# Cross attention of a two-layer perceiver: nine heads summed off ScalarE, three value chunks projected inside the loop, the FFN's entry turned and copied at once

## The chip, the cores and the metric

The program runs on one core of a Trainium2 chip. The metric is device time in microseconds (us) of one execution. Before the change the median of three runs is 215.18 us (215.16 to 215.62).

## The reference

The model is a chain of six residual blocks on `x` (2 batches of 128 rows of 128 numbers), each of them `x = x + block(layernorm(x))`. Blocks 1 to 3 are a plain attention over the context (2 batches of 2048 rows), a self attention with 16 heads, and a linear layer on numbers rounded to a 6-bit grid. Block 4 is the one that the change is about, blocks 5 and 6 are a linear attention and a mixture of 32 experts. Block 4 has 16 heads of 8 numbers each, and its softmax runs over the 128 *queries*, not over the keys:

```python
q = (queries @ Wq + bq).reshape(N, L, H, D)        # L = 128 rows of x
k = (keys @ Wk + bk).reshape(N, S, H, D)           # S = 2048 rows of the context
v = (values @ Wv + bv).reshape(N, S, H, D)
sm = jnp.einsum('nlhd,nshd->nlhs', q, k) / math.sqrt(D)
sm = jax.nn.softmax(sm, axis=1)                    # over the queries
attn = jnp.einsum('nlhs,nshd->nlhd', sm, v).reshape(N, L, H * D)
return attn @ Wo + bo
```

So for each key and head there is a maximum and a sum over the 128 queries, and the reciprocal of the sum can be put on that key's row of values.

## The kernel before, in words

Five engines run lists of instructions of their own, each strictly in the order in which it is written, and wait for one another on semaphores (`wait_ge`). Nothing schedules at run time: the order in the source is the order on the engine.

**The loop of block 4.** A tile `t` is 128 keys; there are 32 tiles, 16 for each batch. The 16 heads are four groups of four; group `k` of all (`k = 4t` to `4t + 3`) is one PSUM bank of 128 keys x 4 heads x 128 queries. For each `k`: TensorE makes the scores (`scores`, L1341), VectorE takes the maximum per key and head (`maxima`, L935), TensorE subtracts it in place (`shift`, L1348), and ScalarE takes the exponential into SBUF. For even `k` that is one wide instruction (`exps`, L689), and the sums are made elsewhere: GpSimd adds halves (L529) and quarters (L536) of those 8 heads, VectorE reduces the rest (`sums`, L940). For odd `k` it is four narrow instructions, one per head (`exps_heads`, L698), each of which also gives its sum; the profile shows a second record after each, ACTIVATION_READ_ACCUMULATOR. VectorE takes the reciprocal of all 16 sums (L951), GpSimd scales the tile's values with it (`scale_values`, L522), and TensorE multiplies the exponentials with these (`apply`, L1362), three tiles later (`ALAG`). Six banks serve the scores: `scores(k)` waits until the exponential of `k - 6` is done. In tile `t` TensorE's order is `shift(4t)`, `scores(4t+3)`, `shift(4t+1)`, `scores(4t+4)`, `apply(t-3)`, `scores(4t+5)`, `shift(4t+2)`, `scores(4t+6)`, `shift(4t+3)`.

**The values.** They are projected in 8 chunks of four tiles (`values(k)`, L1089: four matmuls of 128x128, each two records in the profile), copied out of PSUM by ScalarE (`v_copy(k)`, L570, which raises `v_rows_ready`) and given their bias by GpSimd (`bias_values(k)`, L501). All eight are projected and copied ahead of the loop or as it starts.

**The entry.** Between block 3's rounding and the loop lies a chain: TensorE turns the rounded rows (L1294), ScalarE copies them (L650), TensorE multiplies them (L1303), VectorE takes the statistics of the sum (L762, L763), GpSimd makes `rstd` (L438), VectorE normalises (L774), TensorE turns (L1075), ScalarE copies (L552), TensorE makes the queries (L1319), and ScalarE, VectorE and GpSimd split and spread them (L661, L924, L929, L666, L510). The last keys are finished in the same stretch: `keys_rest(7)` on TensorE (L1083), `k_lo_act(7)` on ScalarE (L565). GpSimd's list there reads `bias_values(0)`, then the two `rstd` of layer norm 3, then `bias_values(1)`.

## Time and profile before

| | |
|---|---|
| median of three runs | 215.18 us |
| the profiled execution | 215.5 us, its span 213.7 us |
| PE (TensorE matmul) busy | 206.2 us, 96% |
| DVE (VectorE) busy | 164.5 us, 77% |
| ACT (ScalarE) busy | 152.1 us, 71% |
| POOL (GpSimd) busy | 112.3 us, 53% |
| granted TensorE clock | 1.00 over the span |
| first wide exponential of the loop | starts at 66.15 us |
| last record of the loop's exponentials | starts at 163.60 us |

Three things help in reading it. Busy time is the union of records, and records of one engine overlap: an instruction's record runs to the moment when its result is acknowledged, while the next has begun. So an engine's true pace is read from the distance between the ends, or the starts, of like instructions, not from their durations. The chain of waits is followed back from the last instruction, from each to what released it. And the loop takes nearly half of the span, at about 3.04 us for a tile, so a tenth of a microsecond per tile is 3 us.

### The profile page before, as it was taken

The numbers are of one execution on the slowest core, as the hardware profiler recorded it, in microseconds if no ns is written. First come the engines' busy times: TensorE is split into PE (matmuls) and PEld (weight loads), VectorE is DVE, ScalarE is ACT, GpSimd is POOL, SyncE is SP. The second block draws the span as 40 slices with busy tenths as digits, with TensorE's granted clock in tenths as the row PEclk, the third lists the DMA queues.
The fourth block names the chain that finished last, engine by engine and source line by source line (L and its number), as shares of the span: only waits on it lengthen the run. The fifth ranks groups of instructions, "written<-read, shape, count | busy, mean of one in ns | idle before, by whom it ended". The sixth has DMA issues, their size and how long they took to land.

```text
span 213.7 us, 5201 instructions
## 1 busy us (share of the span) xinstructions
PE 206.2 (96%) x1680; PEld 141.6 (66%) x1680; DVE 164.5 (77%) x378; ACT 152.1 (71%) x683; POOL 112.3 (53%) x168
## 2 busy tenths in 40 slices
PE   7999999999899899999999999999999999999995
PEld 6568973674896465566556556655666668778984
DVE  3385858569379989999999999999996476654754
ACT  2356166529689999999999999999997155375320
POOL 4770036300567689889897768787776160100000
PEclk9999999999999999999999999999999999999999
DMA  5945009955910354598799532421000000006910
GB/s 118 364 115 124 7 1 255 206 136 159 288 48 20 87 130 102 126 207 160 179 163 252 135 100 78 117 67 41 2 2 3 0 3 0 3 6 174 192 29 25
DMA packets 38488, 22.58 MB, mean 106 GB/s; under 512 B 4889, under 2 KB 37310, under 8 KB 38334
## 3 DMA queue, kind: packets, MB, share of 16 engines
q1 hardware_dynamic: 38318, 22.20, 42.7%
q8 instruction: 13, 0.21, 0.5%
q14 instruction: 13, 0.11, 0.2%
q10 hardware_dynamic: 144, 0.07, 0.1%
HBM read 17.63 MB, written 4.36 MB: 103 GB/s over the span
## 4 chain that ended last, share of the span: by engine, by line
PE 61%; ACT 20%; DMA 8%; issue 5%; DVE 2%; SPq 2%; POOL 1%; ACTq 0%; DVEq 0%
ACT arena L698 13%; PE PS L1341 10%; PE PS L1362 8%; PE PS L1348 7%; DMA big<-wscr 5%; ACT arena L689 4%; PE PS L1246 4%; PE PS L1146 3%; PE PS L1111 3%; PE PS L1089 3%; PE PS L1078 3%; PE PS L1506 2%; DMA cx<-in_ctx_dram 2%; PE PS L1432 2%; PE PS L1194 2%
## 5 line engine op out<-in xcount | busy, mean ns | idle before, releaser
L935 DVE TENSOR_REDUCE mD<-PS 128x4 fp32r<-128x512 f32 x128 | 82.8, 672 | 3.8 <-PE PS L1341 2.3
L698 ACT ACTIVATE arena<-PS 128x128 f32<-128x128 f32 x256 | 78.3, 461 | 0.0
L698 ACT ACTIVATION_READ_ACCUMULATOR arena<-PS 128x1 f32 x256 | 73.8, 394 | 0.0
L1341 PE MATMUL PS<-qst,kst 128*128 128x512 f32 x128 | 54.9, 433 | 1.2 <-ACT arena L698 1.0
L689 ACT ACTIVATE arena<-PS 128x512 f32<-128x512 f32 x64 | 49.0, 766 | 0.4 <-PE PS L1348 0.4
L529 POOL TENSOR_TENSOR half<-arena 128x512 f32<-128x512 f32 x31 | 39.8, 1283 | 13.7 <-ACT arena L689 13.4
L1348 PE MATMUL PS<-mD,minus_r 128*128 128x512 f32 x128 | 43.9, 382 | 0.3 <-DVE mD L935 0.3
L1341 PEld LDWEIGHTS PS<-qst,kst 128*128 128x128 f32 x128 | 23.8, 187 | 22.7 <-issue 8.9
L1362 PE MATMUL PS<-arena,vs 128*32 128x256 f32 x512 | 34.1, 385 | 0.1
L1348 PEld LDWEIGHTS PS<-mD,minus_r 128*128 128x128 f32 x128 | 24.0, 188 | 4.7 <-DVE mD L935 1.8
L438 POOL TENSOR_TENSOR rstd<-mv,mhalf 128x1 f32<-128x1 f32 x12 | 6.5, 552 | 34.9 <-DVE mv L763 34.8
L536 POOL TENSOR_TENSOR quart<-half 128x256 f32<-128x256 f32 x31 | 22.6, 730 | 0.1
L1362 PEld LDWEIGHTS PS<-arena,vs 128*32 128x32 f32 x512 | 13.4, 109 | 14.0 <-issue 7.5
L522 POOL TENSOR_TENSOR vs<-big,rz 128x128 f32<-128x128 f32 x32 | 13.1, 408 | 5.2 <-DVE rz L951 3.1
L738 ACT ACTIVATE arena<-PS,vcol 128x256 f32<-128x256 f32 (+1 forms) x17 | 8.1, 474 | 8.4 <-PE PS L1497 8.3
L501 POOL TENSOR_TENSOR big<-big,rowb 128x512 f32<-128x512 f32 x8 | 10.2, 1281 | 7.0 <-ACT big L570 7.0
L940 DVE TENSOR_REDUCE z<-quart 128x8 f32<-128x256 f32 x31 | 12.7, 410 | 0.3 <-POOL quart L536 0.3
L1032 DVE SCALAR_TENSOR_TENSOR arena<-PS,vcol,arena 128x256 f32<-128x256 f32 (+1 forms) x17 | 8.2, 483 | 5.2 <-ACT arena L738 5.2
L484 POOL TENSOR_TENSOR vm<-v,onesm 128x128 f32<-128x128 f32 x16 | 6.7, 457 | 6.5 <-DVE v L990 3.3
L1496 PE MATMUL PS<-xnT,cxT 128*128 128x256 f32 x32 | 9.7, 386 | 0.0
L1497 PE MATMUL PS<-xnT,cxT 128*128 128x256 f32 x32 | 9.5, 379 | 0.0
L1506 PE MATMUL PS<-wd,arena 128*128 128x128 f32 x64 | 8.9, 281 | 0.1
(216 smaller groups left out, 328.5 us busy)
## 6 DMA issues: line engine op xcount, KB each, us to landing
kst<-kscr SPq DMA_DIRECT2D x64, 128.0 KB, 3.0
kscr<-khi SPq DMA_DIRECT2D x8, 256.0 KB, 3.4
kscr<-arena SPq DMA_DIRECT2D x8, 256.0 KB, 3.6
big<-wscr SPq DMA_DIRECT2D x2, 640.0 KB, 9.5
cx<-in_ctx_dram SPq DMA_DIRECT2D x4, 256.0 KB, 4.6
cx<-in_ctx_dram SPq DMA_DIRECT2D x1, 1024.0 KB, 7.1
big<-wscr SPq DMA_DIRECT2D x2, 256.0 KB, 4.4
wxq<-in_L_xattn_Wq_dram SPq DMA_DIRECT2D x4, 64.0 KB, 4.0
```

Source lines behind the costliest of these rows:

```text
L501: nc.gpsimd.tensor_tensor(rows, rows, rowb[:, RB_XV:RB_XV + 1, :].broadcast_to([128, 4, D]), ALU.add).then_inc(v_biased_ready, 1)
L522: nc.gpsimd.tensor_tensor(vs[:, t % TSLOTS, :, :].rearrange("p g (h d) -> p (g h) d", h=GH), vx[:, t // NT, t % NT, :].rearrange("p (h d) ...
L529: nc.gpsimd.tensor_tensor(half[:, t % 2, :, :, :], ex[:, t % TSLOTS, 0:G:2, :, 0:T // 2], ex[:, t % TSLOTS, 0:G:2, :, T // 2:T], ALU.add). ...
L536: nc.gpsimd.tensor_tensor(quart[:, t % TSLOTS, :, :, :], half[:, t % 2, :, :, 0:T // 4], half[:, t % 2, :, :, T // 4:T // 2], ALU.add).the ...
L689: nc.scalar.activation(ex[:, t % TSLOTS, k % G, :, :].rearrange("p h t -> p (h t)"), PS[:, k % SBANKS, :], ACT.Exp, scale=SCALE).then_inc( ...
L698: last = nc.scalar.activation(ex[:, t % TSLOTS, k % G, h, :], PS[:, k % SBANKS, T * h:T * h + T], ACT.Exp, scale=SCALE, accum_out=z[:, t % ...
L935: v.tensor_reduce(mD[:, k % MSLOTS, :], PS[:, k % SBANKS, :].rearrange("p (h t) -> p h t", h=GH), AX.X, ALU.max).then_inc(d_max_ready, 1)
L940: v.tensor_reduce(z[:, t % TSLOTS, 0:G:2, :], quart[:, t % TSLOTS, :, :, :], AX.X, ALU.add).then_inc(d_sums_ready, 1)
L1341: mm(PS[:, k % SBANKS, :], kst[:, t // 2 % KPAIRS, G * (t % 2) + g, :], qst[:, t // NT, g, :, :].rearrange("p h t -> p (h t)"), start=True ...
L1348: mm(PS[:, k % SBANKS, :], minus_r[:, :], mD[:, k % MSLOTS, :, None].broadcast_to([128, GH, T]), start=False, stop=True, skip_group_check= ...
L1362: last = mm(PS[32 * g:32 * g + 32, heads_bank(t // NT, part), 2 * T * part:2 * T * part + 2 * T], vs[:, t % TSLOTS, g, :], ex[:, t % TSLOT ...
L1506: last = mm(PS[:, 6 + b, 0:D], hidden[:, n, T * b:T * b + T] if n else hidden[0:I + E, 0, T * b:T * b + T], wd[:, n - 1, :] if n else wds[ ...
```

## The change

It has four parts.

1. *Nine heads summed off ScalarE.* The groups are taken in the order `GROUP = [0, 2, 1, 3]`, so that the wide exponentials hold heads 0 to 7 and the narrow ones heads 8 to 15. Head 8 loses its sum on ScalarE (`SUMMED = 9`): one ACTIVATION_READ_ACCUMULATOR less per tile. GpSimd's halves and quarters and VectorE's reduction are 9 heads wide, not 8 (128x576 for 128x512, 128x288 for 128x256).
2. *Value chunks 5, 6 and 7 inside the loop.* One matmul of 128x128 (`values_piece`) stands behind `apply` in each of the tiles 1 to 12; the three copies stand on ScalarE behind the exponentials of tiles 5, 9 and 13, in the middle of each. All three chunks use bank 7, so that a chunk's first piece waits for the copy of the chunk ahead.
3. *The entry turned and copied at once.* Only half of value chunk 0 stands ahead of TensorE's turn of the rounded rows; `keys_rest(7)` and the rest of chunk 0 stand behind the multiply. The copy is VectorE's.
4. *Value chunks in waits.* The other early chunks are dealt anew into the places where TensorE waits (chunks 2 beside the turns, 3 and 4 behind the queries), and their copies likewise on ScalarE. GpSimd's order is as it was, with `bias_values` at tiles 3, 7, 11, 15 for 3, 6, 9, 12. SyncE loads the expert weights two pairs of tiles later, and the first of them waits for the last value copy.

```diff
+GROUP = [0, 2, 1, 3]
+SUMMED = 9
-V_BIAS_TILES = [3, 6, 9, 12]
-V_BANK = [4, 5, 6, 4, 5, 4, 6, 7]
+V_BIAS_TILES = [3, 7, 11, 15]
+V_BANK = [4, 5, 6, 4, 5, 7, 7, 7]
+V_LOOP = 5
+V_TILE = 1
@@ SyncE
-                    sp.wait_ge(v_rows_ready, CHUNKS)
...
-                if n == 6:
+                if n == 8:
+                    sp.wait_ge(v_rows_ready, CHUNKS)
                     sp.dma_start(wg[:, :, :], a["L1_ffn_Wg"].rearrange("e h i -> h e i")).then_inc(ld["moe"], 16)
...
@@ GpSimd
+                summed = ex_heads[:, t % TSLOTS, 0:SUMMED, :]
+                nc.gpsimd.tensor_tensor(half[:, t % 2, :, :], summed[:, :, 0:T // 2],
+                                        summed[:, :, T // 2:T], ALU.add).then_inc(d_halves_ready, 1)
...
@@ ScalarE
             v_copy(0)
-            act.wait_ge(c_xdT_psum_ready, 1)
-            nc.scalar.copy(xnT[:, :, :], PS[:, 7, 0:B * T].rearrange("p (b t) -> p b t", b=B)).then_inc(c_xdT_ready, 1)
-            for k in range(1, 3):
-                v_copy(k)
-            xnT_copy(2)
-            v_copy(3)
+            xnT_copy(2, (0,))
+            v_copy(1)
+            xnT_copy(2, (1,))
+            v_copy(2)
...
             spread_queries(2)
+            v_copy(3)
+            spread_queries(3)
             v_copy(4)
-            spread_queries(3)
-            for k in range(5, CHUNKS):
-                v_copy(k)
...
                 for h in range(GH):
-                    last = nc.scalar.activation(ex[:, t % TSLOTS, k % G, h, :], PS[:, k % SBANKS, T * h:T * h + T],
...
+                    if GH * g + h < SUMMED:
+                        nc.scalar.activation(ex[:, t % TSLOTS, g, h, :], PS[:, k % SBANKS, T * h:T * h + T],
+                                             ACT.Exp, scale=SCALE)
+                    else:
+                        last = nc.scalar.activation(ex[:, t % TSLOTS, g, h, :], PS[:, k % SBANKS, T * h:T * h + T],
+                                                    ACT.Exp, scale=SCALE,
+                                                    accum_out=z[:, t % TSLOTS, g, h:h + 1])
                 last.then_inc(d_exp_sums_ready, 1)
             for u in range(UNITS):
                 exps(u)
                 exps_heads(u)
+                if u in (2 * V_TILE + 8, 2 * V_TILE + 16, 2 * V_TILE + 24):
+                    v_copy(V_LOOP + (u - 2 * V_TILE) // 8 - 1)
@@ VectorE
+            dve.wait_ge(c_xdT_psum_ready, 1)
+            v.tensor_copy(xnT[:, :, :], PS[:, 7, 0:B * T].rearrange("p (b t) -> p b t", b=B)).then_inc(c_xdT_ready, 1)
             for b in range(B):
                 residual_variance(3, b)
...
             def last_sums(t, n):
                 dve.wait_ge(d_exp_ready, 2 * t + n + 1)
+                heads = slice(0, GH) if n == 0 else slice(GH, SUMMED)
...
@@ TensorE
             pe.wait_ge(k_low_act_ready, 4)
-            values(0)
-            keys_rest(CHUNKS - 1)
+            values(0, (0,))
             for b in range(B):
                 pe.wait_ge(c_xd_ready, b + 1)
                 last = nc.tensor.transpose(PS[:, 7, T * b:T * b + T], xn[:, b, :], ident[:, :])
             last.then_inc(c_xdT_psum_ready, 1)
...
-            values(1, (1,))
+            keys_rest(CHUNKS - 1)
+            values(0, (1,))
+            pe.wait_ge(k_low_act_ready, 5)
+            values(1)
+            norm_T(2, (0,))
...
-            values(7)
+
+            def values_piece(t):
+                k, j = V_LOOP + (t - V_TILE) // 4, (t - V_TILE) % 4
+                if j == 0:
+                    pe.wait_ge(v_rows_ready, k)
+                last = mm(PS[:, V_BANK[k], 128 * j:128 * j + 128], cxT[:, k // 4, 4 * (k % 4) + j, :], wxv[:, :],
+                          start=True, stop=True)
+                if j == 3:
+                    last.then_inc(kv_psum_ready, 1)
...
                 if t >= ALAG:
                     apply(t - ALAG)
+                if V_TILE <= t < V_TILE + 4 * (CHUNKS - V_LOOP):
+                    values_piece(t)
```

The next rows are TensorE's list in the loop, from `scores(24)` of tile 5 on, before. `PS<-arena,vs` is `apply(2)`, `PS<-qst,kst` are scores, `PS<-mD,minus_r` shifts.

```order
L1341 MATMUL PS<-qst,kst 128x512 [waits d_exp_ready,d_keys_loaded0]
L1362 MATMUL PS<-arena,vs 32x256 [waits d_vscaled_ready]
L1362 MATMUL PS<-arena,vs 32x256 x7
L1341 MATMUL PS<-qst,kst 128x512 [waits d_exp_sums_ready]
L1348 MATMUL PS<-mD,minus_r 128x512 [waits d_max_ready]
```

The same place in the changed kernel (`PS<-wxv,cxT` is a piece of the values):

```order
L1353 MATMUL PS<-qst,kst 128x512 [waits d_exp_ready,d_keys_loaded0]
L1372 MATMUL PS<-arena,vs 32x256 [waits d_vscaled_ready]
L1372 MATMUL PS<-arena,vs 32x256 x7
L1394 MATMUL PS<-wxv,cxT 128x128 [waits v_rows_ready]
L1353 MATMUL PS<-qst,kst 128x512 [waits d_exp_sums_ready]
L1360 MATMUL PS<-mD,minus_r 128x512 [waits d_max_ready]
```

A piece now stands between `apply(2)` and `scores(25)`, and waits for `v_rows_ready`, that is for ScalarE's `v_copy(5)`. The copy itself stands on ScalarE in the middle of the same tile, behind the four narrow exponentials of `k = 21` (the first of them without its sum) and ahead of the wide one of `k = 22`:

```order
L693 ACTIVATE arena<-PS 128x512 [waits d_quarters_ready,d_applied,d_shifted_ready]
L704 ACTIVATE arena<-PS 128x128 [waits d_rsums_ready,d_shifted_ready]
L707 ACTIVATE arena,z<-PS 128x128 x3
L577 COPY big<-PS 128x512 [waits kv_psum_ready]
L693 ACTIVATE arena<-PS 128x512 [waits d_quarters_ready,d_applied,d_shifted_ready]
```

In the entry TensorE's list before reads, from the first half of value chunk 0 on (`PS<-khi,minus_r` is `keys_rest(7)`, `PS<-ident,xn` the turn of the rounded rows, `PS<-wT,xnT` their multiply):

```order
L1089 MATMUL PS<-wxv,cxT 128x128 x3
L1083 MATMUL PS<-khi,minus_r 128x512 [waits k_high_ready]
L1294 MATMUL PS<-ident,xn 128x128 [waits c_xd_ready] x2
L1260 MATMUL PS<-xb,ident 128x128 [waits x_bias_ready]
L1303 MATMUL PS<-wT,xnT 128x128 [waits wT_ready,c_xdT_ready]
```

(between the last two of these rows stand two matmuls of chunk 1 and the second `PS<-xb,ident`), and after the change:

```order
L1103 MATMUL PS<-wxv,cxT 128x128
L1307 MATMUL PS<-ident,xn 128x128 [waits c_xd_ready] x2
L1274 MATMUL PS<-xb,ident 128x128 [waits x_bias_ready] x2
L1314 MATMUL PS<-wT,xnT 128x128 [waits wT_ready,c_xdT_ready]
L1314 MATMUL PS<-wT,xnT 128x128
L1097 MATMUL PS<-khi,minus_r 128x512 [waits k_high_ready]
L1103 MATMUL PS<-wxv,cxT 128x128 x2
```

`keys_rest(7)` and the second half of chunk 0 moved from ahead of the turn to behind the multiply.

## Rows read from the trace of the kernel before

**Rows 1.** Windows, 10 us of loop: us, busy by engine (records), clock, DMA share, GB/s

```profile
146.00:156.00 10.00, 10.00 (x82) 5.95 (x75) 9.52 (x21) 10.00 (x62) 7.92 (x12) 1.00 0.01 2
```

**Rows 2.** Page, costliest groups: line engine op tiles count | busy, mean ns

```profile
L698 ACT ACTIVATION_READ_ACCUMULATOR arena<-PS 128x1 f32 x256 | 73.8, 394 | 0.0
```

**Rows 3.** Chain of waits: start us, us, what

```profile
66.15 0.60 ACT arena L689
...
72.35 0.49 ACT arena L689
72.84 1.04 ACT arena L698 x8
```

**Rows 4.** Timeline, TensorE, tiles 20 to 22: start us, us, instruction

```profile
127.22 1.07 PE L1362 MATMUL PS<-arena,vs 128*32 128x256 f32 x16
...
130.21 1.07 PE L1362 MATMUL PS<-arena,vs 128*32 128x256 f32 x16
...
133.19 1.07 PE L1362 MATMUL PS<-arena,vs 128*32 128x256 f32 x16
```

**Rows 5.** Timeline, TensorE, tile 5

```profile
80.35 0.38 PE L1348 MATMUL PS<-mD,minus_r 128*128 128x512 f32 x1
...
80.98 1.07 PE L1362 MATMUL PS<-arena,vs 128*32 128x256 f32 x16
81.98 0.50 PE L1341 MATMUL PS<-qst,kst 128*128 128x512 f32 x1
82.32 0.38 PE L1348 MATMUL PS<-mD,minus_r 128*128 128x512 f32 x1
```

**Rows 6.** Timeline, ScalarE, tile 5

```profile
82.53 0.47 ACT L698 ACTIVATION_READ_ACCUMULATOR arena<-PS 128x1 f32 x1
82.73 0.75 ACT L689 ACTIVATE arena<-PS 128x512 f32<-128x512 f32 x1
```

**Rows 7.** Timeline, TensorE, value chunks 4 to 6 ahead of the loop

```profile
61.20 2.84 PE L1089 MATMUL PS<-wxv,cxT 128*128 128x128 f32 x24
```

**Rows 8.** Timeline, TensorE, entry

```profile
52.96 1.16 PE L1089 MATMUL PS<-wxv,cxT 128*128 128x128 f32 x8
53.87 0.48 PE L1083 MATMUL PS<-khi,minus_r 128*128 128x512 f32 x1
54.19 0.38 PE L1294 MATMUL PS<-ident,xn 128*128 128x128 f32 x2
...
55.88 0.71 PE L1303 MATMUL PS<-wT,xnT 128*128 128x128 f32 x4 [0.42 <-ACT xnT L650]
```

**Rows 9.** Timeline, ScalarE, entry

```profile
54.39 0.69 ACT L565 ACTIVATE arena<-PS,vcol 128x512 fp32r<-128x512 f32 x1 [0.29 <-PE PS L1083]
54.98 0.58 ACT L570 COPY big<-PS 128x512 f32<-128x512 f32 x1
55.45 0.39 ACT L650 COPY xnT<-PS 128x256 f32<-128x256 f32 x1
```

**Rows 10.** Timeline, VectorE, entry and start of the loop

```profile
52.46 0.62 DVE L910 SCALAR_TENSOR_TENSOR xn<-qt,rstd,qsc 128x128 f32<-128x128 f32 x2
...
56.74 0.20 DVE L763 BATCH_NORM_AGGREGATE mv<-st 128x2 f32<-128x9 f32 x1
...
64.31 6.87 DVE L935 TENSOR_REDUCE mD<-PS 128x4 fp32r<-128x512 f32 x11
```

**Rows 11.** Timeline, GpSimd, entry

```profile
55.63 1.27 POOL L501 TENSOR_TENSOR big<-big,rowb 128x512 f32<-128x512 f32 x1 [7.01 <-ACT big L570]
57.02 1.06 POOL L438 TENSOR_TENSOR rstd<-mv,mhalf 128x1 f32<-128x1 f32 x2
```

**Rows 12.** Timeline, TensorE, start of the loop

```profile
65.38 0.46 PE L1348 MATMUL PS<-mD,minus_r 128*128 128x512 f32 x1
```

**Rows 13.** Timeline, VectorE, tile 19

```profile
122.23 1.88 DVE L935 TENSOR_REDUCE mD<-PS 128x4 fp32r<-128x512 f32 x3
124.03 0.41 DVE L940 TENSOR_REDUCE z<-quart 128x8 f32<-128x256 f32 x1
```

More of the change, by code:

```diff
@@ L506, in _ @@
             bias_values(1)
-            for g in range(G):
-                gp.wait_ge(d_q_parts_ready, g + 1)
+            for i, g in enumerate(GROUP):
+                gp.wait_ge(d_q_parts_ready, i + 1)
                 nc.gpsimd.tensor_scalar(qst[:, 0, g, 3, :], qsel[:, 0, g, :].bitcast(F32), mask4[:, 3:4], None,
@@ L548, in _, with xnT_copy @@
         def _(act):
-            def xnT_copy(k):
-                for b in range(B):
+            def xnT_copy(k, batches=range(B)):
+                for b in batches:
                     act.wait_ge(xnT_psum_ready, B * k + b + 1)
@@ L921, in _ @@
             v.tensor_scalar(vcol_odd[:, :], vcol[:, V_XQ:V_XQ + G], oddq[:, 0:1], None, ALU.mult).then_inc(consts_dve_ready, 1)
-            for g in range(G):
-                dve.wait_ge(d_q_high_ready, g + 1)
-                v.scalar_tensor_tensor(qsel[:, :, g, :], PS[:, g, 0:B * T].rearrange("p (b t) -> p b t", b=B),
+            for i, g in enumerate(GROUP):
+                dve.wait_ge(d_q_high_ready, i + 1)
+                v.scalar_tensor_tensor(qsel[:, :, g, :], PS[:, i, 0:B * T].rearrange("p (b t) -> p b t", b=B),
                                        vcol[:, V_XQ + g:V_XQ + g + 1],
@@ L1295, in _ @@
             last.then_inc(c_xdT_psum_ready, 1)
-            residual(3, 0)
-            pe.wait_ge(k_low_act_ready, 5)
-            values(1, (0,))
-            residual(3, 1)
+            for b in range(B):
+                residual(3, b)
             pe.wait_ge(c_xdT_ready, 1)
@@ L1304, in _ @@
                    skip_group_check=True).then_inc(proj_psum_ready, 1)
-            values(1, (1,))
-            pe.wait_ge(k_low_act_ready, 6)
-            values(2)
-            pe.wait_ge(v_rows_ready, 1)
-            norm_T(2, (0,))
-            values(3, (0,))
-            norm_T(2, (1,))
-            values(3, (1,))
-            pe.wait_ge(xnT_ready, 6)
-            for g in range(G):
-                if g == 2:
-                    pe.wait_ge(x_bias_ready, 3 * B)
-                mm(PS[:, g, 0:B * T], wxq[:, g, :, :].rearrange("d c r -> d (c r)"), xf, start=True, stop=True).then_inc(d_q_psum_ready, 1)
+            keys_rest(CHUNKS - 1)
[3 more added lines that the diff above has]
+            norm_T(2, (0,))
+            pe.wait_ge(k_low_act_ready, 6)
+            values(2, (0,))
+            norm_T(2, (1,))
+            values(2, (1,))
+            pe.wait_ge(xnT_ready, 6)
+            for i, g in enumerate(GROUP):
+                if i == 2:
+                    pe.wait_ge(x_bias_ready, 3 * B)
+                mm(PS[:, i, 0:B * T], wxq[:, g, :, :].rearrange("d c r -> d (c r)"), xf, start=True, stop=True).then_inc(d_q_psum_ready, 1)
+            pe.wait_ge(v_rows_ready, 1)
+            values(3)
             pe.wait_ge(v_rows_ready, 2)
             values(4)
-            pe.wait_ge(v_rows_ready, 4)
-            values(5)
-            values(6)
             def scores(k):
-                t, g = k // G, k % G
+                t, i = k // G, k % G
+                g = GROUP[i]
                 if k < G:
-                    pe.wait_ge(d_queries_dve_ready, g + 1)
-                    pe.wait_ge(d_queries_act_ready, g + 1)
-                    pe.wait_ge(d_queries_pool_ready, g + 1)
-                    pe.wait_ge(d_q_parts_ready, g + 1)
+                    pe.wait_ge(d_queries_dve_ready, i + 1)
+                    pe.wait_ge(d_queries_act_ready, i + 1)
+                    pe.wait_ge(d_queries_pool_ready, i + 1)
+                    pe.wait_ge(d_q_parts_ready, i + 1)
                 if k == G:
-                    pe.wait_ge(v_rows_ready, 6)
+                    pe.wait_ge(v_rows_ready, V_LOOP)
                 if t == NT:
```

41 lines of the change are left out of this document (20 added, 21 removed).

## The prediction

> **What bounds the kernel now.** I read the page first: PE 96%, DVE 77%, ACT 71% busy. Then the windows, because the change touches one stage above all: in the loop PE and ACT are both at 10.00 of 10.00, DVE at 9.52 [rows 1]. So shares don't say which of the two sets the pace, and distances must. Third the chain of waits, whose pieces go by ends: one wide exponential takes 0.49 us, eight records of narrow ones (four heads) 1.04 [rows 3]. A tile has two of each: 2 x (0.49 + 1.03) = 3.04, times 32 is 97.3, and the loop's exponentials last from 66.15 [rows 3] to about 164.1. ScalarE works without a gap: it is the bound. Fourth TensorE's timeline: where it had been held up once and then catches up, its `apply` starts at 127.22, 130.21 and 133.19 [rows 4], 2.98 to 2.99 apart. That is TensorE's own floor. It has 0.05 us of slack in a tile, and whatever is laid on it above that sets the pace. This is the pivot of the prediction: the change takes from ScalarE and gives to TensorE.
>
> VectorE's floor: three maxima from 122.23 to 124.03 [rows 13] are 0.60 each, four 2.40; with 0.33 for the sums and 0.16 for the reciprocal (both start to start, estimates below their records) 2.9. The ninth head adds 32 columns of 256 to a record of 0.41 [rows 13], under 0.05. It stays under 2.99.
>
> **The change part by part.**
>
> *The sum of head 8.* One read of the accumulator goes from each tile. Its record is 394 ns [rows 2], but records overlap. From one side: four heads with their reads take 1.04 where one wide instruction over the same 512 columns takes 0.49 [rows 3], so a head costs 0.26 with its read and at least 0.12 without; the read is at most 0.14. From the other side it could be 0, if it runs beside the next head. I take 0.09: the narrow instruction has a start-up that the wide one pays once. ScalarE's tile falls from 3.04 to 2.95. That is below TensorE's 2.99, so of 0.09 only 0.05 can be had, even where nothing is added. GpSimd's halves and quarters grow by an eighth; the halves are an addition of 512 columns like the 1.27 of [rows 11], so both together grow by under 0.25, and in the loop it was busy 7.92 of 10.00 [rows 1]. Its result is asked for three tiles later: nothing. Were that cover gone, it would cost these 0.25 per tile.
>
> *The pieces.* A piece is two records; 24 records of the same matmul took 2.84 [rows 7], so 0.11 each, less the last one's tail: 0.22 for a piece. In tiles 1 and 2 there is no `apply` yet (one us free, the length of an `apply`), and it is hidden. In tiles 3 to 12 it stands in TensorE's list behind `apply` and ahead of `scores(4t+5)`: 2.99 + 0.22 = 3.21 per tile against 3.04, 10 x 0.17 = +1.7. Bounds: 0 (it fills a gap) to 0.35, as the first score behind `apply` takes 0.34 (81.98 to 82.32 [rows 5]) and not 0.22, and a second such turn may come.
>
> The Trainium skill (TensorE: Matmul & The Clock Gate, Back-to-back issue gap) gives about 128/2.4 + 2.5 = 56 ns for 128 columns at full clock, half of a record here. By it ten pieces would cost TensorE 1.1 instead of 2.2, and the result would be 218.0. The rows measured this very matmul at 0.11, and they decide.
>
> *The waits of pieces 5 and 9.* The first piece of chunks 6 and 7 waits for the copies that ScalarE makes in the same tile, behind the exponentials of `4t` and `4t+1`. In tile 5 `apply(2)` is over at 81.98, and `shift(21)` ended at 80.73 [rows 5]; the last read of `k = 21` ends at 83.00 [rows 6]. The copy adds 0.48 (54.98 to about 55.45 from one instruction to the next [rows 9]). TensorE would stand from 81.98 to about 83.5: 1.5. ScalarE's queue, which stretches a wide record from 0.60 to 0.75 [rows 3, 6], is gone by then, as TensorE is the slower one: 1.4. Queued behind the waiting piece are `scores(25)`, `shift(22)` and all that follows; for `shift(22)` waits ScalarE, which has nothing else to do once the copy is made. So the two stop each other in turn, and neither makes it up: TensorE's tile of 3.21 is above ScalarE's 2.95. Tiles 5 and 9: 2 x 1.4 = +2.8. Bounds: 0 and 1.6 each. The third copy (tile 13) has no piece behind it; it puts ScalarE 0.48 back, of which the nearly balanced engines absorb some: +0.3.
>
> *The entry.* The turn comes earlier. Rounded rows are ready at 53.08 [rows 10]; half of chunk 0 takes TensorE from 52.96 to 53.5 [rows 8], the turn has its 0.38 [rows 8] and the copy some 0.4 (ScalarE's took 0.39 [rows 9]; VectorE is free). The multiply starts near 54.4 instead of 55.88 [rows 8], 1.5 earlier. But the next link is GpSimd's, and there `bias_values(0)` stands ahead of `rstd`. Before, it began at 55.63, as soon as `v_copy(0)` was done, and `rstd` at 57.02 hardly waited for it (the variance was ready at 56.94) [rows 10, 11]. Now `v_copy(0)` needs `k_lo_act(7)`, that needs `keys_rest(7)`, and that stands behind the multiply: 54.4 + 0.55 for the multiply, + 0.48 [rows 8], + 0.04: `k_lo_act(7)` at 55.5 for 54.39, so the copy at 56.1 for 54.98 [rows 9] and `rstd` at 57.95 for 57.02. The gain of 1.5 turns into a loss of 0.9. In front of the query matmuls ScalarE now has `v_copy(1)` between its two copies: 0.1 more. VectorE's first maximum comes at 65.3 for 64.31 [rows 10]. Against that chunks 5 to 7 are no longer ahead of `shift(0)`: before it stood until 65.38 [rows 12], where the maximum of 0.66 would have let it go at 65.0, and a value copy on ScalarE held the first exponential to 66.15. Now 65.3 + 0.7 + 0.5 = 66.55: +0.4. Bounds: -2.2 (GpSimd not in the way) to +1.0.
>
> *Rest.* Tiles 0 to 2 are ScalarE's: 2.5 x -0.09 = -0.2. From tile 13 on TensorE's 2.99 holds: 18 x -0.05 = -0.9. At the end ScalarE has no queue left (0.75 to 0.60): -0.2. SyncE's loads move to where nobody waits: key loads are issued several tiles ahead, the experts are needed 30 us later: 0.
>
> Sum: 0.4 - 0.2 + 1.7 + 2.8 + 0.3 - 0.9 - 0.2 = +3.9. The profiled execution took 215.5 (span 213.7 and 1.8 around it), so 219.4; the median of the runs is 0.3 lower, so 219.1.
>
> **The rivals.**
>
> *A, faster: ScalarE alone sets the loop.* For it: 10.00 of 10.00 busy [rows 1]. If pieces fit into TensorE's gaps and nobody waits for the copies, the loop changes by 32 x -0.09 + 3 x 0.48 = -1.4; with the entry's +0.4, 214.2; with GpSimd out of the way too, near 211.6. It decides if TensorE's floor is under about 2.75. Against it: two equal distances of 2.99 while it was late [rows 4]. The Trainium skill (Perfetto Trace Analysis, Identifying the Most-Contended Engine) says the engine with the highest occupancy is the one to lighten first, and counts occupancy as a fair measure for ScalarE; that rule leads here, and the trace bears out the 100% but not that lightening it pays.
>
> *B, the waits are hidden.* If ScalarE reached the copies before `apply` is over, 2.8 goes: 216.3. Against it: 83.00 is 1.0 behind 81.98 [rows 5, 6], without the copy.
>
> *C, dearer pieces.* A second slow turn, +0.13 in ten tiles, and a slow restart after each wait: 220.6. The 0.34 of rows 5 speaks for it.
>
> *D, the read was free.* The change doesn't take off ScalarE what it says: tiles 13 to 31 stay at 3.04, the first ones too: +1.1, 220.2.
>
> **How the numbers follow.** Forecast 0.57, C 0.14, D 0.05, B 0.13, A 0.11. The likeliest gives 219.1, by itself 218.2 to 220.0. The range leaves out A and the far ends: 216.0 to 221.0. Within 0.2% (0.4 us, about what a measurement of this kernel can tell) there is only a corner of A or B: 0.03. Faster 0.10, slower 0.87.
>
> **What would show it.** `apply` 3.21 apart in tiles 3 to 12 (A: 2.99 or less; C: 3.35) and 2.99 from tile 14 on (D: 3.04). In tiles 5 and 9 a gap of 1.4 on TensorE ahead of the piece, released by ScalarE's value copy, and one of about 1 on ScalarE right behind the copy, released by a shift. In the entry the multiply near 54.4, and GpSimd's `rstd` near 58, back to back behind `bias_values`. First wide exponential at 66.55. I am wrong if TensorE goes below 2.9 in a tile without a piece, or if the copies come before `apply` is over.

## The result and the profile after

| | before | after |
|---|---|---|
| median, six runs each on one chip | 215.18 us (214.34 to 215.62) | 220.97 us (220.15 to 221.28) |
| ratio, 95% interval | | 1.0259 (1.0229 to 1.0290): slower |
| profiled execution, span | 215.5, 213.7 us | 220.15, 218.4 us |
| first `apply` to last `apply` | 90.08 us | 94.60 us |

The change costs 5.8 us by the medians and 4.7 by the two traces; the profiled execution of after was the fastest of its six. Nearly all of the 4.7 lies between the first `apply` and the last. In three of the versions below (eight heads summed, part one alone, the idle stretch filled) one execution each was over 1.5% above the fastest of the same kernel, and the ratios leave it out; without it their medians are 222.57, 214.18 and 220.16.

The page of the kernel after, its busy shares and the groups on ScalarE that the change touches:

```profile
PE 207.1 (95%) x1680; PEld 142.9 (65%) x1680; DVE 165.4 (76%) x379; ACT 150.2 (69%) x650; POOL 118.4 (54%) x168
...
L707 ACT ACTIVATION_READ_ACCUMULATOR arena<-PS 128x1 f32 x224 | 54.5, 258 | 0.0
...
L693 ACT ACTIVATE arena<-PS 128x512 f32<-128x512 f32 x64 | 40.3, 630 | 5.1 <-PE PS L1360 5.0
...
L704 ACT ACTIVATE arena<-PS 128x128 f32<-128x128 f32 x32 | 10.6, 332 | 0.0
```

The reads of the accumulator are 224 now, not 256, and a record of one is 258 ns, not 394 [rows 2]. ScalarE no longer has a queue in front of it: its wide exponentials wait 5.1 us in all, for TensorE's `shift` (L1360). The bound has moved to TensorE.

The entry, in the timeline of the kernel after (start, length, instruction, and in brackets the idle time before it with what ended it):

```profile
54.48 0.71 PE L1314 MATMUL PS<-wT,xnT 128*128 128x128 f32 x4
...
56.70 1.26 POOL L507 TENSOR_TENSOR big<-big,rowb 128x512 f32<-128x512 f32 x1 [8.01 <-ACT big L577]
57.92 1.06 POOL L444 TENSOR_TENSOR rstd<-mv,mhalf 128x1 f32<-128x1 f32 x2
...
58.97 0.33 PE L1089 MATMUL PS<-ident,xn 128*128 128x128 f32 x1 [2.21 <-DVE xn L785]
...
66.47 0.60 ACT L693 ACTIVATE arena<-PS 128x512 f32<-128x512 f32 x1 [0.81 <-PE PS L1360]
```

The multiply comes 1.40 us earlier than in [rows 8], and `rstd` 0.90 later than in [rows 11], back to back behind `bias_values(0)`. TensorE stands for 2.21 us until the normalised rows come. The first wide exponential is 0.32 later than in [rows 3]. Where a time is given below as so much "behind the rounded rows", it is counted from the start of the VectorE record that makes them: 52.46 before [rows 10], 52.53 after.

Tile 5, TensorE and then ScalarE, timeline of the kernel after:

```profile
81.38 1.07 PE L1372 MATMUL PS<-arena,vs 128*32 128x256 f32 x16
83.73 0.49 PE L1394 MATMUL PS<-wxv,cxT 128*128 128x128 f32 x2 [1.28 <-ACT big L577]
83.98 0.48 PE L1353 MATMUL PS<-qst,kst 128*128 128x512 f32 x1
...
83.02 0.66 ACT L577 COPY big<-PS 128x512 f32<-128x512 f32 x1
84.71 0.60 ACT L693 ACTIVATE arena<-PS 128x512 f32<-128x512 f32 x1 [1.03 <-PE PS L1360]
```

This is the two-way stop: TensorE idles for ScalarE's value copy, and ScalarE, once the copy is out, idles 1.03 us for the shift that stood behind the piece. Where `apply` was followed by a score at once in [rows 5], the piece now stands between.

The starts of `apply` tell the whole loop. From each to the next, beginning in tile 3, in us, read off TensorE's timeline:

| tiles | before | after |
|---|---|---|
| 3 to 12 | 2.99 and 3.10 in turn, sum 30.43 | 3.21 each, but 4.57 in tile 5 and 4.56 in tile 9, sum 34.84 |
| 13 | 2.99 | 3.27 |
| 14, 15 | 3.10, 3.00 | 3.02, 3.00 |
| 16 | 3.08 | 3.39 |
| 18 (change of batch) | 3.73 | 3.73 |
| 19 to 29 | 2.99 to 3.10 | 2.98 to 3.00 |
| 13 to 31 | 59.65 | 59.76 |

Tile 16's 3.39 was in no sum of the prediction. The chain of waits of the kernel after shows what it is, with SyncE's timeline around it:

```profile
117.56 4.45 DMA kst<-kscr
...
122.05 0.49 PE PS L1353
...
112.17 0.82 SPq L408 DMA_DIRECT2D cxT<-in_L_ffn_Wg_dram  x1
113.03 6.94 SPq L381 DMA_DIRECT2D kst<-kscr  x8
120.18 0.73 SPq L410 DMA_DIRECT2D cxT<-in_L_ffn_Wu_dram  x1
```

The first load of expert weights waits for the last value copy (and its place in SyncE's list is two pairs of tiles later). It left at 89.87 before and leaves at 112.17 now. The key loads queued behind it can only go at 113.03, and the first of them holds SyncE for 3.49 us, where the next take 0.45 each. They travel with the weights' transfer beside them; the fourth, issued at 117.56, takes 4.45 us, and a score waits for it until 122.05.

### The profile page after: what moved, and what is told of

Read it like the earlier page. It is cut to its first block, busy times and chain, and to the rows that moved or that the text cites. A ratio compares the mean times of both kernels' runs of the same rounds, so it can differ in the third digit from the quotient of the medians.

```text
span 218.4 us, 5167 instructions
## 1 busy us (share of the span) xinstructions
PE 207.1 (95%) x1680; PEld 142.9 (65%) x1680; DVE 165.4 (76%) x379; ACT 150.2 (69%) x650; POOL 118.4 (54%) x168
## 4 chain that ended last, share of the span: by engine, by line
PE 74%; ACT 8%; DMA 8%; DVE 4%; SPq 2%; issue 2%; POOL 1%; DVEq 0%; ACTq 0%
PE PS L1372 13%; PE PS L1353 13%; PE PS L1360 11%; DMA big<-wscr 5%; PE PS L1260 3%; ACT arena L707 3%; PE PS L1160 3%; PE PS L1125 3%; PE PS L1112 3%; PE PS L1092 2%; PE PS L1527 2%; DMA kst<-kscr 2%; PE PS L1394 2%; PE PS L1453 2%; PE PS L1208 2%; PE PS L1120 2%
## 5 line engine op out<-in xcount | busy, mean ns | idle before, releaser
L707 ACT ACTIVATE arena<-PS 128x128 f32<-128x128 f32 x224 | 61.5, 324 | 0.0
L1353 PE MATMUL PS<-qst,kst 128*128 128x512 f32 x128 | 54.1, 425 | 0.8 <-POOL qst L516 0.4
L707 ACT ACTIVATION_READ_ACCUMULATOR arena<-PS 128x1 f32 x224 | 54.5, 258 | 0.0
L536 POOL TENSOR_TENSOR half<-arena 128x576 f32<-128x576 f32 x31 | 43.9, 1417 | 10.3 <-ACT arena L693 10.3
L1360 PE MATMUL PS<-mD,minus_r 128*128 128x512 f32 x128 | 44.4, 385 | 0.7 <-DVE mD L948 0.6
L693 ACT ACTIVATE arena<-PS 128x512 f32<-128x512 f32 x64 | 40.3, 630 | 5.1 <-PE PS L1360 5.0
L1360 PEld LDWEIGHTS PS<-mD,minus_r 128*128 128x128 f32 x128 | 24.0, 188 | 8.2 <-DVE mD L948 3.3
L543 POOL TENSOR_TENSOR quart<-half 128x288 f32<-128x288 f32 x31 | 24.7, 796 | 0.1
L953 DVE TENSOR_REDUCE z<-quart 128x9 f32<-128x288 f32 x31 | 13.8, 444 | 0.6 <-POOL quart L543 0.6
L704 ACT ACTIVATE arena<-PS 128x128 f32<-128x128 f32 x32 | 10.6, 332 | 0.0
L559 ACT COPY xnT<-PS 128x128 f32<-128x128 f32 x10 | 2.5, 269 | 11.3 <-PE PS L1089 11.3
L1517 PE MATMUL PS<-xnT,cxT 128*128 128x256 f32 x32 | 9.7, 386 | 0.0
```

Of the source, the lines that this page charges most:

```text
L536: nc.gpsimd.tensor_tensor(half[:, t % 2, :, :], summed[:, :, 0:T // 2], summed[:, :, T // 2:T], ALU.add).then_inc(d_halves_ready, 1)
L543: nc.gpsimd.tensor_tensor(quart[:, t % TSLOTS, :, :], half[:, t % 2, :, 0:T // 4], half[:, t % 2, :, T // 4:T // 2], ALU.add).then_inc(d_q ...
L693: nc.scalar.activation(ex[:, t % TSLOTS, GROUP[k % G], :, :].rearrange("p h t -> p (h t)"), PS[:, k % SBANKS, :], ACT.Exp, scale=SCALE).th ...
L704: nc.scalar.activation(ex[:, t % TSLOTS, g, h, :], PS[:, k % SBANKS, T * h:T * h + T], ACT.Exp, scale=SCALE)
L707: last = nc.scalar.activation(ex[:, t % TSLOTS, g, h, :], PS[:, k % SBANKS, T * h:T * h + T], ACT.Exp, scale=SCALE, accum_out=z[:, t % TSL ...
L953: v.tensor_reduce(z_heads[:, t % TSLOTS, 0:SUMMED], quart[:, t % TSLOTS, :, :], AX.X, ALU.add).then_inc(d_sums_ready, 1)
```

## Experiments

Theory: the loss is two copies that come half a tile late (2.7), twelve pieces of 0.22 that a TensorE at its floor can't hide (10 of them on the path), and a GpSimd order that turns the entry's gain into a loss. Rivals: the waits only stand where ScalarE was late anyway; pieces are dearer or cheaper than two records; nine summed heads are themselves a loss. Medians are of six executions where no other number is given. Ratios are to the kernel before on the same chip, differences to after are between medians (of other chips, on which the kernel before took 215.31, 215.02 and 215.14 where it took 215.18 beside after).

**The copies one half tile earlier.**

```diff
-                if u in (2 * V_TILE + 8, 2 * V_TILE + 16, 2 * V_TILE + 24):
-                    v_copy(V_LOOP + (u - 2 * V_TILE) // 8 - 1)
+                if u in (2 * V_TILE + 7, 2 * V_TILE + 15, 2 * V_TILE + 23):
+                    v_copy(V_LOOP + (u + 1 - 2 * V_TILE) // 8 - 1)
```

> The changed kernel with the three value copies of the loop one unit earlier, at the end of tiles 4, 8 and 12 instead of the middle of tiles 5, 9 and 13. My theory (TensorE's piece waits for the copy, 1.36 us in each of tiles 5 and 9 in the profile of the changed kernel): both gaps go, every apply from tile 3 to 12 is 3.21 apart, and the time falls by 2.7 to about 218.2. Rival (the gap is ScalarE's own lack of time and comes back elsewhere, as the copy still takes 0.48 of it): 1 us or less is gained, about 220.

217.45 us (216.69 to 219.34), ratio 1.0100 (1.0047 to 1.0153), 3.5 below after. TensorE's timeline in tiles 5 and 6:

```profile
82.87 1.07 PE L1372 MATMUL PS<-arena,vs 128*32 128x256 f32 x16
83.87 0.49 PE L1394 MATMUL PS<-wxv,cxT 128*128 128x128 f32 x2
...
86.14 1.07 PE L1372 MATMUL PS<-arena,vs 128*32 128x256 f32 x16
87.14 0.49 PE L1394 MATMUL PS<-wxv,cxT 128*128 128x128 f32 x2
```

The piece follows `apply` at once, and the distance is 3.27 instead of 4.57. The copy itself costs 0.06. First to last `apply` is 91.62, against 94.60: 2.6 from the two gaps, 0.39 from tile 16, where the wait for keys is gone too. So the key wait hangs on the same copies. What the 3.5 of the medians holds beyond these 3.0 isn't shown; the two profiled executions also differ outside the loop, by chance: this one had its clock lowered in the entry (first exponential 14.97 us behind the rounded rows, 13.94 in after) and waited 1.4 us less behind the loop (on this wait see the part on the spread below).

**The expert weights two pairs of tiles later still**, with the wait in front of them.

```diff
-                if n == 8:
+                if n == 10:
                     sp.wait_ge(v_rows_ready, CHUNKS)
...
-                if n == 10:
+                if n == 12:
...
-                if n == 12:
+                if n == 13:
```

> The changed kernel with SyncE's wait for the last value copy, and the expert load behind it, two pairs of tiles later (the two other expert loads go to pairs 12 and 13). Theory (the wait holds back the key loads that are queued behind it on SyncE, and TensorE stands 0.4 us for keys in tile 16 of the profile): the 3.39 of that tile becomes 2.99 and the time falls by 0.4 or, if the timed runs lost more there than the profiled one (220.97 against 220.15), up to 1.2. Rival (that gap is chance of the DMA queues, not the wait): no change, 220.9.

220.39 us (219.78 to 221.40), ratio 1.0233 (1.0188 to 1.0277), 0.6 below after. Tile 16 takes 3.00 instead of 3.39 and the gaps of tiles 5 and 9 stay (4.56, 4.58). The four key loads that after's score waited for go from 110.36 here and have landed by 114.61, ahead of the weights. The 0.4 of the trace is shown; the 0.6 of the medians lies inside the intervals.

This run's profile had something else in it. Windows of one microsecond in the entry: busy time (records) of PE, PEld, DVE, ACT, POOL, then the granted clock, DMA share and GB/s:

```profile
57.00:58.00 1.00, 0.00 (x0) 0.00 (x0) 0.00 (x0) 0.00 (x0) 1.00 (x2) 1.00 1.01 282
...
61.00:62.00 1.00, 1.00 (x4) 0.76 (x3) 0.04 (x1) 0.57 (x1) 0.40 (x1) 0.50 0.12 33
62.00:63.00 1.00, 1.00 (x4) 0.81 (x3) 0.96 (x3) 0.85 (x2) 0.46 (x1) 0.50 0.00 0
...
64.00:65.00 1.00, 1.00 (x11) 1.00 (x10) 0.97 (x3) 0.83 (x3) 0.98 (x2) 1.00 0.00 0
```

After the 2.21 us in which TensorE idled, the granted clock goes to 0.50, the 1.2 GHz level, from a little after 60 to 64 us, just under the query matmuls. In 61:62 and 62:63 TensorE has 4 records each, where after's own profile, with the clock at 1.00, has 7 and 10. From the rounded rows to the first exponential it is 14.86 us here and 13.94 in after's own profile: 0.9 lost. In the profile of the early copies the same stretch cost 1.0.

**GpSimd's `rstd` ahead of the value bias.**

```diff
-            bias_values(0)
             layer_norm(3)
+            bias_values(0)
```

> The changed kernel with GpSimd's two rstd of layer norm 3 ahead of the bias of value chunk 0. Theory (GpSimd's order turned the earlier multiply into a loss): rstd follows the variance at about 55.6 instead of 57.97, the next stop is TensorE's value chunk 1 ahead of the turn, so the turn comes at 56.7 instead of 59.1, and the whole falls by 2.2 to 2.4, to about 218.7. Rival (something else in the entry is as late as GpSimd, for instance ScalarE, which still has the low part of the keys and value chunk 0 to copy): 0.5 or less is gained.

217.85 us (217.23 to 219.12), ratio 1.0124 (1.0079 to 1.0170), 3.1 below after. GpSimd's timeline:

```profile
56.01 1.06 POOL L444 TENSOR_TENSOR rstd<-mv,mhalf 128x1 f32<-128x1 f32 x2 [6.91 <-DVE mv L774]
57.10 2.51 POOL L507 TENSOR_TENSOR big<-big,rowb 128x512 f32<-128x512 f32 x2
```

Now `rstd` waits for the variance alone. It comes 3.08 us behind the rounded rows (5.39 in after, 4.56 before) and the first exponential 11.64 behind (13.94; 13.69): 2.3 gained, by swapping two lines. TensorE has no idle stretch in front of the turns, and its clock was 1.00 in all six runs. But tile 16 now takes 4.06: of the 2.3 the key wait, longer by 0.67, takes back a part. The two profiled spans differ by 1.1 only; this one is of the second slowest of its six runs and after's of the fastest of its six, so the 3.1 of the medians is the fairer figure, and what it holds beyond 2.3 less 0.7 isn't settled; executions with a lowered clock, which after has and this one hasn't, can be a part.

**Eight heads summed, not nine.**

```diff
-SUMMED = 9
+SUMMED = 8
```

> The changed kernel with 8 heads summed off ScalarE instead of 9, so that only the first part of the change is undone. Theory (the pieces and waits make TensorE the bound up to tile 12, and from 13 on ScalarE's 3.04 against TensorE's 2.99 is all there was to gain): applies 3.21 apart up to tile 12 as before, 3.04 from there, +0.9, about 221.9. Rival (removing the read gave nothing): 221.0. Rival (ScalarE is the bound everywhere): +2.9, about 223.9.

222.60 us (221.24 to 225.32), ratio 1.0311 (1.0263 to 1.0359), 1.6 above after. With head 8's read back on ScalarE the pieces' tiles are still 3.21 apart: TensorE sets them. The waits of tiles 5 and 9 are 0.1 longer (4.66 twice). In the tiles without a piece the distances go to 2.99 and 3.09 in turn as before the change, TensorE's timeline:

```profile
137.25 1.07 PE L1372 MATMUL PS<-arena,vs 128*32 128x256 f32 x16
140.24 1.07 PE L1372 MATMUL PS<-arena,vs 128*32 128x256 f32 x16
143.30 1.07 PE L1372 MATMUL PS<-arena,vs 128*32 128x256 f32 x16
```

First to last `apply` is 95.76 for 94.60: the ninth head is worth 1.2 in this kernel, by the trace; 0.35 of it is again in tile 16 and 0.2 in the two longer waits.

**The first part alone**, on the kernel before: `GROUP`, `SUMMED = 9` and all that reads them.

```diff
+GROUP = [0, 2, 1, 3]
+SUMMED = 9
...
+                    if GH * g + h < SUMMED:
+                        nc.scalar.activation(ex[:, t % TSLOTS, g, h, :], PS[:, k % SBANKS, T * h:T * h + T],
+                                             ACT.Exp, scale=SCALE)
```

> The kernel before with the first part of the change alone: order of the groups, 9 heads summed off ScalarE. My theory (TensorE's own 2.99 stands right behind ScalarE's 3.04): every apply from tile 3 on is 2.99 apart save the one of the turn of batches at 3.73; 0.8 to 1.2 less than before, about 214.2. Rival (ScalarE alone sets the loop, and a read of 0.09 goes from 32 tiles): 2.9 less, 212.4. Rival (nothing is gained): 215.3.

214.23 us (213.51 to 217.91, twelve runs), ratio 0.9951 (0.9925 to 0.9977): faster, by 0.8. By its trace 0.7 of it lies from the first to the last `apply` (89.36 for 90.08). `apply` in TensorE's timeline, tiles 8 to 10, and GpSimd ahead of it:

```profile
89.66 1.07 PE L1376 MATMUL PS<-arena,vs 128*32 128x256 f32 x16
92.64 1.07 PE L1376 MATMUL PS<-arena,vs 128*32 128x256 f32 x16
95.76 1.07 PE L1376 MATMUL PS<-arena,vs 128*32 128x256 f32 x16
...
88.89 1.30 POOL L505 TENSOR_TENSOR big<-big,rowb 128x512 f32<-128x512 f32 x1
```

Distances are 2.98 to 3.00 but for tiles 6, 9, 12 and 15, with 3.04, 3.12, 3.08 and 3.10: 0.4 together. These are each three tiles behind a `bias_values` (tiles 3, 6, 9, 12), which pushes GpSimd's halves back by 1.3. In the loop GpSimd is busy 8.53 of 10.00 us here for 7.92 in [rows 1], and has no room to take that in. That is an argument from the distances; no run moved the bias alone. The two versions at the end speak for it: their `bias_values` stand at tiles 3, 7, 11 and 15, and the longer distances move along, to tiles 10 and 14 (3.03 both) in the one and 6 and 14 (3.06, 3.02) in the other.

**The third part alone**, on the kernel before.

```diff
-            act.wait_ge(c_xdT_psum_ready, 1)
-            nc.scalar.copy(xnT[:, :, :], ...
+            dve.wait_ge(c_xdT_psum_ready, 1)
+            v.tensor_copy(xnT[:, :, :], ...
...
-            values(0)
-            keys_rest(CHUNKS - 1)
+            values(0, (0,))
...
+            keys_rest(CHUNKS - 1)
+            values(0, (1,))
```

> The kernel before with the third part alone: half of value chunk 0 ahead of the turn, VectorE's copy, the last keys and the rest of chunk 0 behind the multiply. Theory (GpSimd's bias of chunk 0 stands ahead of rstd and is now later): the multiply 1.5 earlier, rstd 0.8 to 0.9 later, the first exponential 0.9 to 1.0 later, since all value chunks are still ahead of the loop; 216.2. TensorE waits some 1.4 us for rstd, less than the 2.2 of the changed kernel. Rival (the earlier copy is a gain by itself): 214.3 or less.

216.34 us (216.02 to 216.71), ratio 1.0066 (1.0041 to 1.0092): slower, by 1.3. From the rounded rows the multiply comes after 1.95 us (3.42 before), `rstd` after 5.39 (4.56), the first exponential after 14.51 (13.69): the gain of 1.5 is turned into a loss of 0.8 at GpSimd, without any other part. The spans of the two traces differ by 0.7; the rest of the 1.3 isn't resolved. TensorE's idle time in front of the turns is shorter than in after, since a whole chunk more stands there:

```profile
58.93 0.30 PE L1075 MATMUL PS<-ident,xn 128*128 128x128 f32 x1 [1.41 <-DVE xn L772]
```

The clock stayed at 1.00 in all six runs.

**Parts one and three with `rstd` first**, on the kernel before; the edits are the three shown.

> The kernel before with parts one and three, and GpSimd's rstd of layer norm 3 ahead of the bias of chunk 0; all values ahead of the loop. Theory: the turn of the normalised rows comes 0.7 earlier than before (value chunks 1 and 2 stand ahead of it on TensorE), the loop gives 1.0: 213.6, faster than the kernel before. Rival (the entry's gain is eaten by value chunks 4 to 6 ahead of the first scores): 214.3.

213.06 us (212.78 to 214.12), ratio 0.9921 (0.9893 to 0.9949). This is the fastest, 2.0 below before on its chip and 7.9 below after. No value chunk is in the loop. `rstd` comes 3.09 us behind the rounded rows and the first exponential 12.93 (13.69), and first to last `apply` is 89.27.

**All three remedies on the kernel after**: copies early, weights late, `rstd` first.

> The changed kernel with all three mends: copies one unit earlier, expert loads two pairs later, rstd first; the pieces stay where they are. If the causes are separate and add up (3.5, 0.6 and 3.1 by their medians, some of each being the clock, which only falls once): 214.6 to 215.0, no faster than the kernel before, because ten pieces of 0.22 still lengthen TensorE's tiles. Rival (the causes overlap): 216 or more.

214.64 us (213.64 to 215.30, twelve runs), ratio 0.9981 (0.9957 to 1.0005): no difference from before can be told. First to last `apply` is 91.60, as with the early copies alone; with the gaps, the key wait and the GpSimd order away, 6.3 of after's time is gone, and what is left of the loop's loss is the pieces: 91.60 against 89.27.

**Each piece twice**, with the early copies. The second matmul writes what the first wrote.

```diff
-                last = mm(PS[:, V_BANK[k], 128 * j:128 * j + 128], ...
+                for _ in range(2):
+                    last = mm(PS[:, V_BANK[k], 128 * j:128 * j + 128], ...
```

> The kernel with the copies one unit earlier (a1_copies_early, 217.45), in which each of the 12 pieces is computed twice. My theory (a piece is 0.22 of TensorE's time, and in tiles 3 to 12 all of it lengthens the tile): applies 3.43 apart for 3.21, 10 x 0.22 = +2.2, about 219.7. Rival (the Trainium skill's 56 ns for 128 columns, TensorE: Matmul & The Clock Gate, Back-to-back issue gap, two records per piece): +1.1. Rival (half of a piece's cost is a turn between kinds of matmul, and a second one in a row is cheaper): +1 to +1.5.

220.65 us (219.67 to 222.23), ratio 1.0260 (1.0216 to 1.0305), 3.2 above the early copies alone. TensorE's timeline:

```profile
78.25 1.07 PE L1372 MATMUL PS<-arena,vs 128*32 128x256 f32 x16
79.25 0.71 PE L1395 MATMUL PS<-wxv,cxT 128*128 128x128 f32 x4
79.72 0.48 PE L1353 MATMUL PS<-qst,kst 128*128 128x512 f32 x1
...
81.69 1.07 PE L1372 MATMUL PS<-arena,vs 128*32 128x256 f32 x16
```

Four records last 0.71 where two last 0.49: 0.11 each. The distance is 3.43 or 3.44 in all ten tiles, 0.22 over 3.21, and from first to last `apply` it is +2.08. The two profiled spans differ by 2.08 as well, but only because two chances cancel: here the first exponential comes 1.6 earlier (1.0 of it because the other execution had the lowered clock), and the wait behind the loop is 1.9 longer (3.70 for 1.79). The remaining 1.1 of the medians lies outside the loop or in the spread (each interval is about 1 us wide to a side); what it is, stays open.

**TensorE kept busy in the idle stretch**: after, with ten matmuls of 128x128 whose results nobody reads, ahead of the turns.

```diff
+            for _ in range(10):
+                mm(PS[:, 1, 0:128], ident[:, :], cxT[:, 0, 0, :], start=True, stop=True)
             norm_T(2, (0,))
```

> The changed kernel with ten matmuls of 128x128 that nobody uses, in the 2.2 us in which TensorE waits for GpSimd's rstd in the entry. In some executions the granted clock falls to 0.50 behind that wait, for 3.5 us, and the first exponential then comes 0.9 later. Theory (the wait makes it fall): clock 1.00 in all executions, the highest times go, the median falls by 0.3 to 0.8 to about 220.5. Rival (the fall has another cause): clocks of 0.992 as often as in the changed kernel (3 of 6), median 221.0.

220.39 us (219.69 to 223.01), ratio 1.0240 (1.0201 to 1.0278), 0.6 below after. The window that had been empty, and the one where the clock had been down:

```profile
57.00:58.00 1.00, 1.00 (x11) 1.00 (x10) 0.00 (x0) 0.00 (x0) 1.00 (x2) 1.00 1.00 281
...
61.00:62.00 1.00, 1.00 (x6) 0.87 (x6) 0.49 (x2) 0.91 (x3) 0.20 (x1) 1.00 0.13 33
```

The mean clock over the span was 1.00 in all six runs; but of the doubled pieces on the same chip, which have the idle stretch of 2.21, only one run in six showed the lower clock, so these six can't tell whether the filling prevents it. Nor do the medians resolve the few tenths that it could bring. And the profile shows a loss elsewhere: tile 16 takes 4.50 here, the key transfer 5.10 us instead of 4.45. The key wait varies between executions.

**Value chunks where TensorE has room.** First, chunk 5 behind the first three scores, chunks 6 and 7 in halves in tiles 0 and 2, their copies early, weights early, `rstd` first.

```diff
-V_BANK = [4, 5, 6, 4, 5, 7, 7, 7]
+V_BANK = [4, 5, 6, 4, 5, 6, 7, 7]
...
+                if t in (0, 2):
+                    if t == 2:
+                        pe.wait_ge(v_rows_ready, 7)
+                    values(6 + t // 2, (0,))
```

> The changed kernel with GpSimd's rstd first, value chunk 5 behind the first three scores, and chunks 6 and 7 in halves in tiles 0 and 2, in which TensorE has no apply yet; their copies at the end of tile 0 and in the middle of tile 2; expert loads as in the kernel before. Theory (TensorE has 1 us free per tile there, and no piece waits for a copy of its own tile): applies 2.99 apart from tile 3 on, first exponential 1.5 to 2 earlier than before, ScalarE pays 1.0 for two copies while it is the bound: 213.0 to 213.8. Rival (the chunk of tile 2 waits for the copy of chunk 6 as in the changed kernel, or ScalarE's two copies cost all of the entry's gain): 215 or more.

213.35 us (212.59 to 214.48, eight runs), ratio 0.9924 (0.9897 to 0.9951). `apply` is 3.29 apart in tile 3, 3.01 in tile 4 and 2.99 from then on (3.03 twice, and the change of batch): what is put into the tiles without an `apply` costs the later ones 0.3 in tile 3 and no more. But it isn't free where it stands. The first exponential comes 12.12 behind the rounded rows, 0.81 earlier than with all values ahead of the loop (12.93), and from it to the first `apply` it is 9.30 us for 8.47: the gain at the entry is spent in tiles 0 to 2, where ScalarE now makes two of the copies.

Then only chunk 7 inside, in tile 1.

```diff
+                if t == 1:
+                    pe.wait_ge(v_rows_ready, 6)
+                    values(7, (0,))
```

> As b6_free_tiles (213.35), but only chunk 7 inside the loop, in tile 1; chunks 5 and 6 behind the first three scores with their copies ahead of the loop. Theory: ScalarE has one copy less while it is the bound, TensorE 0.9 more ahead of the first shift, of which about half is hidden: 213.0 to 213.4, as b4. Rival (everything ahead of the loop is late for the first shift): 214.

213.62 us (212.87 to 214.58, twelve runs), ratio 0.9937 (0.9908 to 0.9967). `apply` 2.99 to 3.06 apart from tile 3 on, 89.10 in all, and the first exponential 13.02 behind the rounded rows, the first `apply` 8.95 behind that. This and the two other fast versions can't be told from one another (213.06, 213.35, 213.62), so no placing of value chunks inside the loop was shown to beat having them all ahead of it.

## Why the prediction was right, and where not

The direction and the mechanism held. The traces allow each term to be laid beside its size.

| term | predicted | by the traces |
|---|---|---|
| entry, first exponential | +0.4 | +0.3 |
| tiles 0 to 2 | -0.2 | -0.3 |
| pieces and two waits, tiles 3 to 12 | +4.5 | +4.4 |
| third copy, tile 13 | +0.3 | +0.28 |
| tiles 13 to 31 and the end | -1.1 | -0.55 |
| SyncE's loads | 0 | +0.39 |
| behind the loop | 0 | +0.15 |
| sum | +3.9 | +4.7 |

**The bound.** Right. TensorE's floor of 2.99, read off two equal distances [rows 4], is what the tiles without a piece go to once ScalarE is lightened.

**The pieces.** Right: 3.21, and 3.43 with twice the work. The doubled piece measured 0.11 per record, two records to a matmul, as [rows 7] had it. The Trainium skill (TensorE: Matmul & The Clock Gate, Back-to-back issue gap) has 56 ns for a matmul of 128 columns by itself and about 81 ns in a stream of weight loads and matmuls; the prediction took the first alone. The trace agrees with neither as the price of a record: by 81 the ten pieces would cost 1.6, an estimate, where they cost 2.2. The second slow turn of rival C didn't come: its sign was 3.35.

**The waits.** Right, 1.36 and 1.35 against 1.4; the early copies took both away. Rival B is refuted.

**The entry.** Right link by link: the multiply at 54.48 (near 54.4 predicted), `k_lo_act(7)` at 55.47 (55.5), `rstd` at 57.92 (57.95), the first exponential at 66.47 (66.55). With GpSimd out of the way the prediction's bound was -2.2 against before; the swap brought 11.64 against 13.69, -2.05.

**SyncE's loads, costed at nothing: wrong.** The step looked at where a load stands and when its data is needed. The wait that came in front of it was not followed: behind it in the same list stand the key loads, which the prediction said were issued several tiles ahead. The wait for the copy, the held issue of 3.49 and the slower transfer together used up these tiles. It costs 0.39 in after's trace, 1.07 once the entry is faster, 1.5 in one execution.

**The gain of tiles 13 to 31: twice too large.** It was taken as 0.05 in each of 18 tiles. The change of batch (tiles 18 to 22) is a wait of 3.73 in both kernels. Before, ScalarE worked through part of it, and TensorE then caught up at 2.99 a tile; after, TensorE is at its floor and catches up nothing: 0.07 gained over five tiles for 0.25. And the last four distances (2.76, 2.75, 1.00, 0.97) were TensorE's before as well, so the 0.2 taken for the end wasn't there either. The 0.05 itself is right, tile for tile.

**Never in the sum: the clock, and the spread.** The median lies 1.9 above the forecast: 0.75 is the sum's miss against the profiled execution, 0.8 is after's median above its profiled execution, which is the fastest of six, and 0.3 is the adjustment for before, where it was the other way round. In three of after's six runs the mean clock is 0.992 (220.99, 221.03, 221.28), and a stretch at 0.50 costs 0.9 in the entry. But two runs at full clock took 220.77 and 220.95, so the clock alone doesn't explain the 0.8.

A place where executions differ shows when all fourteen traces are laid side by side. From the last record of `apply` they run alike to within 0.02 us for 32 us, whatever the version. A little later, at 36.9 us, VectorE begins to wait for the last of the loads that hand the routing weights round (`big<-wscr`, 640 KB), which takes 9.4 to 11.4 us from issue to landing. VectorE's timeline at that step, the longest wait (part one alone) and the shortest (early copies):

```profile
205.47 0.76 DVE L1053 TENSOR_TENSOR arena<-arena,big 128x256 f32<-128x256 f32 x2 [3.85 <-DMA big<-wscr]
...
207.44 0.76 DVE L1054 TENSOR_TENSOR arena<-arena,big 128x256 f32<-128x256 f32 x2 [1.79 <-DMA big<-wscr]
```

After's profile waits 3.16 there and before's 3.01. The whole stretch behind the loop is between 47.1 and 48.9 us, though no version changes an instruction in it. So a single profiled span can be off by almost 2 us for this reason alone, and the stretches of the loop and the entry are the better measure of a change. Whether this is the other part of the 0.8 stays open, as those executions weren't profiled.

**The rivals A and D.** A held ScalarE to be the engine to lighten. The Trainium skill (Perfetto Trace Analysis, Identifying the Most-Contended Engine) points the same way, to the engine with the highest occupancy. The trace agrees with the 100% and not with the prize: 32 reads less at 0.09 each would be 2.9, and the first part alone brought 0.8. D is refuted too. ScalarE's timeline of the kernel after has both kinds of narrow exponential side by side:

```profile
132.91 0.31 ACT L704 ACTIVATE arena<-PS 128x128 f32<-128x128 f32 x1
133.07 0.32 ACT L707 ACTIVATE arena<-PS 128x128 f32<-128x128 f32 x1
...
133.32 0.33 ACT L707 ACTIVATE arena<-PS 128x128 f32<-128x128 f32 x1
```

From start to start it is 0.16 without the read and 0.25 with it: the read costs 0.09, as predicted. The distances bear it out: with head 8's read back they return to 2.99 and 3.09 in turn, and without it they are TensorE's.

## What to carry to other kernels

Before work is moved from a full engine to another, read the other's floor where it had been late and was catching up; the gain ends there, and everything that is put on it above that is paid in full, tile for tile. When a wait is moved with a load, follow the whole queue behind it, not the load alone. Before a difference of two spans is read as the change's, see which stretches it lies in. And when a link of a chain comes earlier, look at what stands in front of the next link on its engine: here two swapped lines were worth 2.3 us.
